# Second product's pieces, the turns of the feed-forward tokens and the router's small products in even slots only

### What is the reference?

```
x = x + xattn0(layernorm(x), ctx, ctx, mask)
x = x + ffn0(layernorm(x))
x = x + xattn1(layernorm(x), ctx, ctx)
x = x + ffn1(layernorm(x))

# xattn: softmax(q k^T / sqrt(16)) v, per head, then w_O and bias
# ffn0:  mask = top 4 of the 16 router logits (x @ router_w.T + router_b)
#        y = relu(mask * (x @ w1.T + b1)) @ w2.T + b2
# ffn1:  y = gelu(x @ w1 + b1) @ w2 + b2
```

### What was edited?

The second product's pieces may stand only in even slots (2, 2, 2 and 3 per step, as they had in odd ones). The turns of the feed-forward part's tokens move from slots 3 and 5 to 4 and 6 in the first layer, and the router's logits, turn and penalties from slots 1, 3 and 7 to 2, 4 and slot 0 of the next step. What empties or follows them on the other engines moves along.

```diff
+    def y_at(t, s):
+        r = ffn_at(t, F_TURN, -1)
+        slots = (4, 6) if r is not None and r < B else (3, 5)
+        return (r, slots.index(s)) if r is not None and s in slots else None
...
-                        while len(placed.get(u, ())) >= (0, 2, 0, 2, 0, 2, 0, 3)[u % 8]:
+                        while len(placed.get(u, ())) >= (2, 0, 2, 0, 2, 0, 3, 0)[u % 8]:
                             u += 1
...
-                    r = ffn_at(t, F_TURN, -1)
-                    if r is not None and s in (3, 5):
-                        turn("y", "f", r, s // 4)
+                    if y_at(t, s) is not None:
+                        turn("y", "f", *y_at(t, s))
                     r = ffn_at(t, F_TURN + 1, 0)
-                    if r is not None and r < B and s == 1:
+                    if r is not None and r < B and s == 2:
                         logits(r)
...
-                    if r is not None and r < B and s == 3:
+                    if r is not None and r < B and s == 4:
                         turn_logits(r)
-                    if r is not None and r < B and s == 7:
+                    r = ffn_at(t, F_TURN + 2, 1)
+                    if r is not None and r < B and s == 0:
                         turn_penalties(r)
```

More of the change, by code:

```diff
@@ L175, in slot_turns @@
             yield ("p", *project_at(t, s)), "act", 1
-        r = ffn_at(t, F_TURN, -1)
-        if r is not None and s in (3, 5):
-            yield ("y", r, s // 4), "act", 0
+        if y_at(t, s) is not None:
+            yield ("y", *y_at(t, s)), "act", 0
         r = ffn_at(t, F_TURN + 1, 0)
-        if r is not None and r < B and s == 1:
+        if r is not None and r < B and s == 2:
             yield ("l", r), "act", 1
@@ L887, in _ @@
                     r = ffn_at(u // 8, F_TURN + 1, 0)
-                    if r is not None and r < B and u % 8 == 1:
+                    if r is not None and r < B and u % 8 == 2:
                         logit_rows(r)
@@ L897, in _ @@
                         turned_x(r, s // 4)
[L898 to L902, removed]
+                    if y_at(t, s) is not None:
+                        turned_xf(*y_at(t, s))
+                    r = ffn_at(t, F_TURN + 2, 1)
+                    if r is not None and r < B and s == 0:
                         penalty_rows(r)
@@ L1078, in _ @@
                     r = ffn_at(t, F_TURN + 1, 0)
-                    if r is not None and r < B and 3 <= s <= 6:
-                        route(r, s - 3)
+                    if r is not None and r < B and 4 <= s <= 7:
+                        route(r, s - 4)
                     for l in range(2):
@@ L1258, in _ @@
                         normalise("f", r)
-                    if r is not None and s in (4, 6):
-                        token_halves(r, s // 2 - 2)
+                    if y_at(t, s - 1) is not None:
+                        token_halves(*y_at(t, s - 1))
                     r = ffn_at(t, F_TURN + 1, 0)
```

### What does the profiler show before the change?

The page is one execution under the profiler, slowest core; times in us unless marked ns, Lnnn a source line. Parts: engine busy times, 40 slices in busy tenths (PEclk is TensorE's granted clock), DMA queues, the critical chain, the costliest instruction groups (busy, mean ns, idle before and its releaser), DMA issues. The chain is left out here.

```text
span 1344.7 us, 22470 instructions
## 1 busy us (share of the span) xinstructions
PE 1249.8 (93%) x7676; PEld 501.6 (37%) x7676; DVE 851.9 (63%) x1643; ACT 807.1 (60%) x1491; POOL 611.1 (45%) x741
## 2 busy tenths in 40 slices
PE   4799999999999999999999999999999998999997
PEld 1222324333343333433334333323232232567665
DVE  3898876576565655656556465678787787344433
ACT  1277675655556556565565555567767678755554
POOL 7335864645536455353543543336452210653540
PEclk8699999999999999999999999999999999999999
DMA  6543444322413224132251322424335241110000
GB/s 173 139 110 103 119 129 119 91 77 76 104 37 97 71 65 107 61 89 62 61 114 50 84 53 72 104 77 123 107 89 136 72 128 42 34 48 17 26 23 32
DMA packets 103284, 111.63 MB, mean 83 GB/s; under 512 B 19456, under 2 KB 81664, under 8 KB 103168
## 3 DMA queue, kind: packets, MB, share of 16 engines
q1 hardware_dynamic: 90272, 92.32, 27.1%
q10 hardware_dynamic: 12896, 17.84, 4.0%
HBM read 63.21 MB, written 46.66 MB: 82 GB/s over the span
## 5 line engine op out<-in xcount | busy, mean ns | idle before, releaser
L920 DVE TENSOR_REDUCE nmax<-ps 128x1 bf16<-128x512 f32 x1024 | 652.5, 686 | 348.4 <-PE ps L556 346.6
L784 ACT ACTIVATE probs<-ps 128x512 f32<-128x512 f32 x1024 | 551.6, 596 | 407.3 <-PE ps L571 406.7
L585 PE MATMUL ps_o<-probs,v_sb 128*32 128x512 f32 x2048 | 273.3, 604 | 9.8 <-ACT oraw L816 6.1
L556 PE MATMUL ps<-stack 48*128 48x512 f16 x1024 | 217.4, 384 | 13.7 <-ACT q L810 9.0
L689 PE MATMUL ps<-w,hT 128*128 128x256 f16 x1536 | 209.1, 274 | 15.6 <-DVE x_sb L973 12.0
L571 PE MATMUL ps<-stack 49*128 49x512 f16 x1024 | 204.0, 386 | 5.0 <-ACT probs L784 4.4
L671 PE MATMUL ps<-xnTf,w 128*128 128x512 f16 x768 | 187.1, 380 | 4.4 <-ACT probs L784 3.4
L689 PEld LDWEIGHTS ps<-w,hT 128*128 128x128 f16 x1536 | 135.7, 98 | 103.0 <-issue 68.4
L571 PEld LDWEIGHTS ps<-stack 49*128 49x128 f16 x1024 | 49.8, 93 | 328.7 <-issue 154.0
L965 DVE SCALAR_TENSOR_TENSOR hT<-h,up,hT 128x512 f16<-128x512 f32 x64 | 53.6, 838 | 113.9 <-ACT hT L847 113.8
L1230 POOL CAST hT<-h 128x512 f16<-128x512 f32 x64 | 39.2, 612 | 181.4 <-ACT h L839 181.4
(11 more groups left out here) (107 smaller groups left out, 1154.5 us busy)
## 6 DMA issues: line engine op xcount, KB each, us to landing
img<-qhl SPq DMA_DIRECT2D x192, 128.0 KB
stack<-img SPq DMA_DIRECT2D x62, 384.0 KB, 6.0
oscr<-oraw ACTq DMA_DIRECT2D x64, 256.0 KB, 4.0
rbc<-rscr SPq DMA_DIRECT2D x32, 256.0 KB
num<-oscr SPq DMA_DIRECT2D x32, 256.0 KB
cT<-in_ctx SPq DMA_DIRECT2D x15, 512.0 KB, 3.8
x_sb<-in_x SPq DMA_DIRECT2D x8, 512.0 KB, 4.8
out<-x_sb SPq DMA_DIRECT2D x8, 512.0 KB, 2.9
```

The lines of the kernel that those rows point to most:

```text
L556: last = pe.matmul(out_ap, stack[rows, q, qt * P:(qt + 1) * P], stack[rows, k, :], start=True, stop=not masked)
L585: last = pe.matmul(ps_o[32 * j:32 * (j + 1), :], v_sb[:, r % 2, kt * H + (g % TB) * G + j, :], probs[:, n % 3, j, :], start=(kt == 0), sto ...
L784: act.activation(probs[:, e % 3, j, :], ps[:, BANK["e", g, kt, j], :], ACT.Exp, scale=1.0 / DH**0.5).then_inc(kdrained, 1)
L920: dve.tensor_reduce(nmax[:, g % 2, c:c + 1], ps[:, BANK["s", g, qt, pair, a], :], AX_X, ALU.max).then_inc(qdrained, 1)
```

### How fast was the old version?

| | before |
|---|---|
| time, median of 3 runs | 1348.14 us (1347.43 to 1348.55) |
| profiled execution: its time, its span | 1346.62 us, 1344.7 us |
| PE busy | 1249.8 us (93%) |
| DVE busy | 851.9 us (63%) |
| ACT busy | 807.1 us (60%) |
| POOL busy | 611.1 us (45%) |

### What was predicted before the run?

TensorE, busy nearly all of the stretch, was taken as the bound. Bank waits and the sum's wait, less 1.6 us for switches, made about 5 us a run, 41 over eight runs: 1389 us, range 1358 to 1410.

### Did it help?

New time over old: 1.0274, so slower.

The changed kernel takes 1385.81 us (median of 4 runs, 1382.13 to 1386.03) against 1347.79 us for the kernel before in the same comparison: 38.0 us more, ratio 1.0274, 95% interval 1.0259 to 1.0289. The profiled execution took 1386.03 us, its span is 1384.1 us. The mean granted clock of TensorE was 0.986 to 0.987 in three of the four runs and 0.990 in the one of 1382.13 us.

The account below looks back on a forecast made before the run.

Parts of the forecast that it names:

- The mechanism: Even slots' first query scores: TensorE arrives before the bank from the even slot before is emptied, 0.41 us behind hidden tiles.
- odd slots would fall from 2.30 to about 1.54 us: Plain odd slots: taking out the second product's two pieces removes 0.76 us of 2.30, leaving about 1.54 us.
- the query scores would wait: Even slots' first query scores: waits of 0.41 us behind hidden tiles, about 0.3 behind projections, nearly 0.76 behind values or outputs.
- the last term: Query scores behind values and outputs: already waiting up to 0.2 us, so nearly all of 0.76 becomes waiting; 3.0 us a run.
- the count: Waits in a run's 16 pairs: six hidden tiles 2.5 us, two projections 0.6, four values or outputs 3.0.
- one switch between kinds of matmul: TensorE, each pair of slots: one switch of about 0.1 us goes, 1.6 us a run, 13 us gained at most.
- the second product's wait for the previous run's sum: TensorE at the second product: this wait grows by about 0.6 us a run, as one short slot lies between.
- pairs with the row of maxima: Slot pairs holding the row of maxima: cost about nothing, as that wait of TensorE stays.

### Why was the prediction right?

The prediction said 1389 us, 1358 to 1410, and slower at 0.85; measured were 1385.8. The mechanism held; that the total came so close is partly luck. The main cause of the loss is that the odd slots became shorter than the time in which the other engines empty a bank: the fixed bank table mostly gives the first query score of an even slot the bank of the product made two slots before, and TensorE now arrives before ScalarE or VectorE has emptied it. With the changed order kept and only that bank given out later, the kernel took 1353.4 us, so 31 of the 38 us came back; the same edit in the kernel before was worth nothing (1345.8 against 1346.7 us).

- That odd slots would fall from 2.30 to about 1.54 us: an odd slot after the change took 1.53 us.
- That the query scores would wait 0.41 us behind a hidden tile, about 0.3 behind queries and keys, and 0.76 behind values and outputs: the mechanism and the order hold. The trace's idle times are 0.31 to 0.40, 0.21, and 0.66 to 0.75 us, but they begin only when the key scores' matmul ends. Where they need not wait, the query scores start 0.23 us after the key scores and run beside them; counted from there they come 0.47 to 0.56, 0.38, and 0.82 to 0.91 us late, a little more than forecast. Behind outputs the kernel before was 0.06 us late already (561.27 to 561.56 us) and no matmul's row shows idle time there: the 0.2 us from which the last term was taken is idle time of weight loads. What was too large is the count: six hidden tiles and two projections a run. Between 456 and 540 us, about one run, four, one, and four behind values and outputs wait: 2.0, 0.4 and 3.4 us late in sum, 5.7 us where 6.1 was forecast. The others of a run stand behind odd slots that are longer than 1.53 us for another reason, such as those with the row of maxima.
- That one switch between kinds of matmul, about 0.1 us, would go in each pair: with the banks given out later, an odd slot and an even one with a first product take 4.59 us, and by subtraction 4.36 us without their remaining wait, against 2.30 + 2.16 = 4.46 before (an even slot with a first product ran from 503.89 to 506.05). By this estimate the gain is there, 0.10 us. The Trainium skill, "TensorEngine Tiling (Array Packing)", section "Key Properties", says that a change of the array's tiling drains TensorE; the 0.10 us agrees with that in kind, though no run here separates a drain from a weight load that comes late.
- That the second product's wait for the previous run's sum would grow by about 0.6 us a run: this step failed. It grew by 0.15 (3.8 us in six waits before, 3.9 in five after). TensorE now stands in the waits for banks shortly before, and VectorE gets the sum done meanwhile. With those waits taken away it did grow, by 0.4 us each, to 5.1 us in five.
- That pairs with the row of maxima cost about nothing: roughly. That row's own wait for a bank was there before too, but covered: the leading piece ran in it (574.36 to 574.98 us). Now it is bare, 0.56 us in each step, 17.9 us over the kernel against 0.6. The odd slot is still shorter, 2.17 us instead of 2.74; but 0.57 us gained for 0.76 us of matmuls moved leaves 0.19 us a step, about 0.8 us a run, before the switch gives its part back.
- Left out of the sum: the moved turns and router products bring waits of their own. In even slots, the turned tokens hand their bank to a score in the slot right behind; TensorE's rows show 0.15 and 0.43 us of idle time a run for them and 0.47 for the logits. Counted to the work that follows, these slots are 0.53, 0.82 and 0.86 us late, about 2.2 us a run. In turn, three waits of the kernel before are gone, those ahead of first products, of turns and of the second product for GpSimd (2.8, 2.8 and 2.5 us between 350 and 800 us), about 1.5 us a run. With the turns and the router's products alone moved, the kernel took 1357.9 us, 11.3 us more than before.
- Also left out: the moved turns of the first run. Ahead of the first hidden tile, TensorE stands for 1.82 us until ScalarE, which itself waits for GpSimd, has copied the second half of the turned tokens, and the granted clock is then 0.50 from 185 to 190 us. This step takes 19.5 us instead of 14.2 in all three kernels that move the turns, and 14.2 in the kernel that moves only the pieces: 5.3 us in the profiled executions.

So the total came out close partly by luck. From one row of maxima to the one four steps later, a run takes 87.4 us instead of 83.0: 4.3 us more, where about 5 was forecast, and about 33 us of the 38. The other 5.3 us come from the step ahead of the first hidden tile, which the forecast does not have. With the banks given out later a run takes 83.9 us, with the pieces alone moved 86.8, with the turns and the router's products alone moved 84.1. The terms read here (5.7 for the bank waits, 0.15 for the sum, 2.2 for the small products, 0.8 for the row of maxima, less 1.5 for waits that are gone and 1.6, as forecast, for the switches) make 5.8 us a run; what gives the other 1.4 us back is not shown.

### What carries over to other kernels?

When work is moved from one stretch of a fixed schedule to another, look at what used its time as cover: here 0.76 us of matmuls hid the emptying of a bank, and the moved work was, by the estimate above, no dearer in its new place. In a static rotation of buffers, give out last what is emptied last; a guess wrong by 0.2 slots in the table cost nothing as long as slots were long, and 31 us once every second one was short. A wait that repeats once per stage with the same length is worth more reading than the busy share; and where two matmuls would have run side by side, the idle time in front of the second one is less than what the wait costs.

### What was not expected of the hardware?

The two query scores of a slot read different partitions of `stack` (from 0 and from 64 on) and run side by side: together they are busy 0.38 us, and the next work starts 0.31 us after they do. In the run with the banks given out later, where the second one's bank often came free late, they then run one after the other: 0.61 us busy, and the next work 0.54 us after the start (462.23 to 462.77). A bank that is late by little thus costs 0.23 us.

The granted clock fell behind one wait: TensorE stood 1.82 us ahead of the first hidden tile, where the kernel before has no such wait, and the clock was then 0.50 from 185 to 190 us, the lower of its two levels (1.2 instead of 2.4 GHz). It fell in the same place in the runs with the banks given out later and with the turns and the router's products alone moved, which have the same wait, and stayed at 1.00 there in the three kernels that leave the turns in odd slots. How the 5.3 us divide between wait and clock is not separated here.
